# A new cyclic order for all stages of a software-pipelined language-model layer

## The edit

Every entry of `SCHEDULE` gets a new place and new stage numbers; the pieces themselves stay as they are. The order allows for the durations that stores, gathers and spreads have in the trace. The numbers that the program derives from the list (which bank holds what, and the counts to wait for) follow it. Some lines of the diff:

```diff
 SCHEDULE = [
...
-    ("dv_ob", 0, -25), ("pe_lora", 0, -8), ("act_d", 0, -30), ("dv_scan", 0, -24), ("sp_spread", 10, -14),
...
-    ("gp_kv", 8, -33), ("act_mx0", 0, -28), ("pe_agT", 0, -7), ("dv_scan", 14, -24),
+    ("dv_mus", 1, -29), ("pe_bs", 0, -11), ("act_yT", 1, -36), ("gp_kv", 5, -36), ("dv_scan", 5, -30),
+    ("sp_spread", 11, -15), ("pe_agT", 0, -9), ("act_v", 1, -34), ("dv_gate", 1, -30), ("gp_kv", 6, -36),
+    ("dv_agl", 0, -28), ("pe_mus", 1, -10), ("act_c", 1, -34), ("dv_mus", 2, -29), ("sp_spread", 12, -15),
+    ("gp_kv", 7, -36), ("pe_lora", 0, -9), ("dv_lora", 0, -28), ("act_mx0", 0, -33), ("dv_mus", 3, -29), ("gp_add", 0, -35),
+    ("pe_proj", 0, -10), ("act_f", 0, -36), ("dv_lora", 1, -28), ("sp_spread", 13, -15), ("pe_mus", 2, -10),
...
+    ("sp_spread", 9, -14), ("act_k", 0, -33), ("pe_mus", 0, -9), ("dv_on", 0, -30), ("gp_gather", 0, -33),
+    ("dv_gate", 0, -29), ("act_v", 0, -33), ("pe_zr", 1, -9), ("dv_scan", 4, -29), ("sp_spread", 10, -14),
+    ("gp_kv", 4, -35), ("act_yT", 0, -35), ("pe_red", 0, -10), ("dv_mus", 0, -28),
 ]
```

More of the change, by code:

```diff
@@ L45 @@
 SCHEDULE = [
-    ("dv_scan", 15, -25), ("pe_zr", 1, -9), ("act_f", 0, -32), ("gp_kv", 9, -34), ("dv_prod", 6, -25),
-    ("sp_spread", 9, -14), ("pe_proj", 0, -9), ("act_c", 0, -30), ("dv_prod", 7, -25), ("gp_add", 1, -33),
-    ("dv_ob", 0, -25), ("pe_lora", 0, -8), ("act_d", 0, -30), ("dv_scan", 0, -24), ("sp_spread", 10, -14),
-    ("gp_bonus", 0, -34), ("pe_bs", 0, -10), ("dv_ob", 1, -25), ("act_f", 1, -32), ("dv_out", 0, -26), ("gp_kv", 10, -34),
-    ("pe_mus", 1, -9), ("act_z", 0, -29), ("dv_zl", 0, -23), ("sp_spread", 11, -14), ("pe_w2", 0, -9), ("dv_out", 1, -26),
@@ new lines @@
+    ("sp_spread", 11, -15), ("pe_agT", 0, -9), ("act_v", 1, -34), ("dv_gate", 1, -30), ("gp_kv", 6, -36),
+    ("dv_agl", 0, -28), ("pe_mus", 1, -10), ("act_c", 1, -34), ("dv_mus", 2, -29), ("sp_spread", 12, -15),
+    ("gp_kv", 7, -36), ("pe_lora", 0, -9), ("dv_lora", 0, -28), ("act_mx0", 0, -33), ("dv_mus", 3, -29), ("gp_add", 0, -35),
+    ("pe_proj", 0, -10), ("act_f", 0, -36), ("dv_lora", 1, -28), ("sp_spread", 13, -15), ("pe_mus", 2, -10),
+    ("dv_scan", 6, -30), ("gp_gate", 0, -37), ("act_f", 1, -36), ("dv_scan", 7, -30), ("pe_wo", 0, -12), ("act_d", 0, -34),
@@ new lines @@
+    ("gp_kv", 8, -36), ("dv_zg", 0, -29), ("sp_zg", 0, -14), ("pe_w2", 0, -10), ("dv_mus", 4, -29), ("act_sq", 0, -35),
+    ("gp_kv", 9, -36), ("dv_scan", 8, -30), ("pe_wo", 1, -12), ("dv_prod", 2, -30), ("sp_spread", 14, -15),
+    ("act_store", 0, -36), ("gp_kv", 10, -36), ("pe_xT", 0, -9), ("dv_mus", 5, -29), ("act_z", 0, -33), ("dv_scan", 9, -30),
+    ("pe_xT", 1, -9), ("gp_kv", 11, -36), ("dv_h2", 0, -31), ("sp_spread", 15, -15), ("act_rg", 0, -35), ("pe_mus", 3, -10),
+    ("dv_h2", 1, -31), ("gp_add", 1, -35), ("act_th", 0, -34), ("dv_prod", 3, -30), ("pe_proj", 1, -10), ("dv_mus", 6, -29),
@@ new lines @@
+    ("sp_spread", 0, -14), ("gp_bonus", 0, -36), ("act_zr", 0, -33), ("pe_mus", 4, -10), ("dv_scan", 10, -30),
+    ("dv_mus", 7, -29), ("act_c", 2, -34), ("gp_add", 2, -35), ("pe_pv", 0, -10), ("dv_prod", 4, -30),
+    ("sp_spread", 1, -14), ("act_y", 0, -35), ("pe_red", 1, -11), ("dv_scan", 11, -30), ("gp_kv", 12, -36),
+    ("dv_scan", 12, -30), ("act_zr", 1, -33), ("pe_yT", 0, -12), ("dv_mus", 8, -29), ("gp_add", 3, -35),
+    ("sp_spread", 2, -14), ("pe_yT", 1, -12), ("act_th", 1, -34), ("dv_mus", 9, -29), ("gp_kv", 13, -36),
@@ new lines @@
+    ("dv_scan", 13, -30), ("pe_pv", 1, -10), ("act_agT", 0, -32), ("dv_prod", 5, -30), ("sp_spread", 3, -14),
+    ("pe_ffn", 0, -12), ("gp_kv", 14, -36), ("act_bs", 0, -34), ("dv_yl", 0, -31), ("dv_yl", 1, -31), ("pe_ffn", 1, -12),
+    ("act_c", 3, -34), ("gp_kv", 15, -36), ("dv_scan", 14, -30), ("sp_spread", 4, -14), ("pe_red", 2, -11),
+    ("dv_scan", 15, -30), ("act_t2", 0, -33), ("gp_delta", 0, -34), ("dv_prod", 6, -30), ("pe_red", 3, -11),
+    ("act_s1", 0, -32), ("dv_prod", 7, -30), ("sp_spread", 5, -14), ("gp_add", 4, -35), ("pe_fT", 0, -12),
@@ new lines @@
+    ("dv_ob", 0, -30), ("act_c", 0, -33), ("dv_ob", 1, -30), ("pe_fT", 1, -12), ("gp_mix0", 0, -34), ("act_n1", 0, -32),
+    ("dv_out", 0, -31), ("sp_spread", 6, -14), ("pe_proj", 4, -10), ("dv_out", 1, -31), ("gp_kv", 0, -35),
+    ("act_ew", 0, -33), ("dv_scan", 0, -29), ("pe_z", 0, -9), ("dv_scan", 1, -29), ("sp_spread", 7, -14), ("gp_kv", 1, -35),
+    ("act_xT", 0, -32), ("pe_var", 0, -11), ("dv_ruk", 0, -29), ("act_s2", 0, -35), ("dv_prod", 0, -29), ("gp_sq", 0, -36),
+    ("pe_pg", 0, -10), ("dv_scan", 2, -29), ("sp_spread", 8, -14), ("act_xT", 1, -32), ("pe_zr", 0, -9), ("gp_kv", 2, -35),
@@ L76 @@
+    ("dv_zl", 0, -28), ("act_n2", 0, -35), ("dv_scan", 3, -29), ("pe_pg", 1, -10), ("gp_kv", 3, -35), ("dv_prod", 1, -29),
+    ("sp_spread", 9, -14), ("act_k", 0, -33), ("pe_mus", 0, -9), ("dv_on", 0, -30), ("gp_gather", 0, -33),
+    ("dv_gate", 0, -29), ("act_v", 0, -33), ("pe_zr", 1, -9), ("dv_scan", 4, -29), ("sp_spread", 10, -14),
+    ("gp_kv", 4, -35), ("act_yT", 0, -35), ("pe_red", 0, -10), ("dv_mus", 0, -28),
 ]
```

## The computation

```python
h = W[x] + A[x] @ B                                        # embedding, 512 wide
y = layernorm(h); delta = shift(y) - y
z = tanh((y + delta * mu_x) @ Wx1).reshape(.., 5, 32)
mr, mw, mk, mv, mg = einsum('blnr,nrd->blnd', z, Wx2)
r = (y + delta * mr) @ Wr
w = tanh((y + delta * mw) @ Ww1) @ Ww2 + bw
k = (y + delta * mk) @ Wk; v = (y + delta * mv) @ Wv; g = (y + delta * mg) @ Wg
decay = exp(-exp(w))
for t in range(1024):                                      # S: 8 x 16 per head
    kv = k[t] x v[t]
    o[t] = r[t] . (S + bonus * kv)
    S = S * decay[t] + kv
h = h + (groupnorm(o) * gn_w + gn_b) * silu(g) @ Wo
h = h + layernorm(h) @ binarise(W_ffn).T + bias
```

## Baseline

| | |
|---|---|
| median of 3 runs | 1772.49 us (1766.19 to 1786.18) |
| the profiled execution | 1761.06 us, its span 1759.3 us |
| mean granted TensorE clock | 0.975 of full speed |
| TensorE busy | 1604.5 us |
| VectorE busy | 1517.1 us |
| GpSimd busy | 1394.2 us |
| ScalarE busy | 1069.3 us |
| store of a block, median from issue to landing | 5.1 us |
| gather of half a block, median from issue to landing | 5.9 us |

### Profiler output for the unedited kernel

The page is one execution under the profiler, slowest core; times in us unless marked ns, Lnnn a source line. Parts: engine busy times, 40 slices in busy tenths (PEclk is TensorE's granted clock), DMA queues, the critical chain, the costliest instruction groups (busy, mean ns, idle before and its releaser), DMA issues.

```text
span 1759.3 us, 28164 instructions
## 1 busy us (share of the span) xinstructions
PE 1604.5 (91%) x9504; PEld 1220.0 (69%) x9504; DVE 1517.1 (86%) x2358; ACT 1069.3 (61%) x2121; POOL 1394.2 (79%) x978
## 2 busy tenths in 40 slices
PE   2889999999999999999999999999899999999974
PEld 1667767777777777777777777677777777777752
DVE  4399989899998989899889998899889989899991
ACT  4346765666666666566666666566566656566443
POOL 4588888788888888888878888888878888878750
PEclk9899999999999999999999999999999999999997
DMA  7343445544445554344555444555434455534440
GB/s 254 69 97 73 99 110 125 118 101 87 93 102 125 125 113 101 79 97 111 125 125 110 90 90 97 114 124 125 105 70 93 107 125 125 112 81 93 92 92 24
DMA packets 169453, 184.50 MB, mean 105 GB/s; under 512 B 19424, under 2 KB 154208, under 8 KB 169184
## 3 DMA queue, kind: packets, MB, share of 16 engines
q1 hardware_dynamic: 155488, 144.95, 40.2%
q0 software_dynamic: 5120, 20.98, 4.4%
q10 hardware_dynamic: 8704, 16.78, 2.6%
HBM read 29.53 MB, written 16.78 MB: 26 GB/s over the span
## 4 chain that ended last, share of the span: by engine, by line
PE 55%; DMA 20%; POOL 7%; DVE 6%; issue 5%; ACT 3%; SPq 3%; POOLq 0%; DVEq 0%; ACTq 0%
PE W L882 20%; PE W L1047 12%; DMA h<-in_tok,idx_u 10%; DMA out_h<-h 5%; DMA vB<-vT 4%; PE O L1031 4%; PE W L968 4%; PE W L954 4%; POOL kv L432 3%; PE W L1060 3%; SPq L352 3%; PE W L889 3%; DVE state L829 2%; PE W L1019 2%; PE W L1011 2%
## 5 line engine op out<-in xcount | busy, mean ns | idle before, releaser
L829 DVE TENSOR_TENSOR_SCAN state<-DK,state,kv 128x256 f32<-128x256 f32 x1024 | 697.0, 731 | 19.3 <-POOL kv L432 17.6
L432 POOL TENSOR_TENSOR kv<-vB,kT 128x512 f32<-128x512 f32 x512 | 647.7, 1278 | 50.0 <-DMA vB<-vT 42.5
L422 POOL TENSOR_TENSOR mx<-mx,xT 128x1024 f32<-128x1024 f32 x160 | 349.2, 2183 | 82.1 <-DVE mx L803 82.1
L839 DVE TENSOR_TENSOR state<-state,R 128x1024 f32<-128x1024 f32 x256 | 302.9, 1203 | 0.0
L803 DVE TENSOR_TENSOR mx<-W,delta 128x512 f32<-128x512 f32 x320 | 212.5, 681 | 52.8 <-PE W L954 47.0
L1047 PE MATMUL W<-wo_s,yT 128*128 128x512 f32 x512 | 233.5, 600 | 8.6 <-POOL yT L454 8.0
L882 PE MATMUL W<-mx,wg_s 128*128 128x256 f32 x1024 | 232.5, 380 | 0.0
L882 PE MATMUL W<-mx,wv_s 128*128 128x256 f32 x1024 | 226.2, 379 | 0.0
L882 PEld LDWEIGHTS W<-mx,wg_s 128*128 128x128 f32 x1024 | 192.9, 191 | 26.0 <-issue 0.8
L882 PEld LDWEIGHTS W<-mx,wv_s 128*128 128x128 f32 x1024 | 192.1, 190 | 24.9
L1047 PEld LDWEIGHTS W<-wo_s,yT 128*128 128x128 f32 x512 | 98.6, 198 | 103.8 <-issue 92.9
(11 more groups left out here) (111 smaller groups left out, 2901.3 us busy)
## 6 DMA issues: line engine op xcount, KB each, us to landing
vB<-vT SPq DMA_DIRECT2D x1024, 128.0 KB, 3.3
out_h<-h ACTq DMA_DIRECT2D x32, 512.0 KB, 5.1
zs<-zs SPq DMA_DIRECT2D x32, 64.0 KB, 2.5
state<-in_wx SPq DMA_DIRECT2D x1, 1280.0 KB, 9.1
wv_s<-in_wv SPq DMA_DIRECT2D x1, 1024.0 KB, 17.3
state<-in_w_ffn_t SPq DMA_DIRECT2D x1, 1024.0 KB, 22.1
state<-in_w_ffn SPq DMA_DIRECT2D x1, 1024.0 KB, 25.7
h<-in_tok,idx_u POOLq DMA_INDIRECT x64, 5.9
```

What stands on the lines that cost most here:

```text
L422: nc.gpsimd.tensor_tensor(m, m, xT[:, n.off % 2, :, 1:TB + 1], ALU.add).then_inc(p_add, 1)
L432: nc.gpsimd.tensor_tensor(kv[:, v % KVRING, :, :], vB[:, u % VRING, :, :], kT[:, j.off % 2, :, :], ALU.mult)\
L829: ins = nc.vector.tensor_tensor_scan(state[:, v, hh, 1:TB + 1], d_t[:, hh, :], kv[:, v % KVRING, hh, :], state[:, v, hh, 0:1], ALU.mult, A ...
L839: nc.vector.tensor_tensor(s, s, R[:, :].rearrange("p (m a t) -> p m a t", m=1, a=HH).to_broadcast([P, 2, HH, TB]), ALU.mult)\
```

## Expected

TensorE was taken as the bound (busy 91%, VectorE 86%). Removing 2.37 us of wait less 0.9 us of new waits nets 1.45 us for 31 blocks, 45 us: 1772.5 to about 1728 us, range 1690 to 1772 us.

## Timing with the edit

New time over old: 0.966, so faster.

The new order takes 1711.79 us (median of 4 runs, 1710.52 to 1715.92) against 1769.45 us of the kernel before on the same chip (median of 4, 1766.19 to 1786.18). The ratio is 0.966 with a 95% interval of 0.9595 to 0.9724: faster, by about 58 us. The span of the profiled execution is 1714.1 us.

A forecast was written before the change was run, and what follows sets the result against it.

The forecast's parts named there:

- the wait goes nearly whole: At the turn of the gathered rows, TensorE's 2.37 us wait per block for the gather was expected to nearly vanish.
- The price of z: Shift-rank projection z, moved ahead of the gathered rows' turn: taken as 16 matmuls of a projection, 3.62 us.
- The sum "over 4 us": Between FFN end and the rows' turn: z, zr1, one head reduction and bonus sum give rows over 4 us more.
- The new waits: Between the turn and the low-rank product only mus1 (0.82 us) remains; estimated 0.9 us per block of new waits.
- the sum: Net gain on TensorE's path: 2.37 us of wait removed less 0.9 us of new waits, 1.45 us per block.
- start and end stay as they are, and 31 blocks gain: Pipeline start and end were to stay unchanged, with the net 1.45 us gained in 31 blocks, 45 us.
- The strongest way to the other side: Three short hand-overs each open about 1 us: 3 us against 2.37 us per block, about 1792 us; slower, chance 0.16.

## Afterwards

### Why the prediction was right, and where its terms were off

The forecast was 1728 us, a gain of 45 us. The medians gained 58 us, and the two traced executions, which the account below can follow, 45 us. **The main cause is that TensorE stopped waiting for the gathered rows of the next block: 2.37 us on average in each period of 51.90 us before, none after.** The runs show it from both sides. In the old order, with most stores left out so that the gather could start sooner, the time fell from 1773.9 to 1708.9 us with that wait cut to 0.89 us, and the same change to the new order, where there is no such wait, gave only 11.6 us. In the new order, with the gather alone issued 5.3 us later, the wait came back with 3.19 us per block, and the time rose from 1711.8 to 1834.2 us.

TensorE's account per block, from 300 to 1550 us, comes from these rows by windows (busy time of PE first, the granted clock third from the end), of the kernel before and of the new order:

```profile
300.00:1550.00 1250.00, 1189.93 (x7144) 909.76 (x7143) 1128.50 (x1759) 798.28 (x1589) 1046.02 (x723) 0.99 0.49 106
```

```profile
300.00:1550.00 1250.00, 1222.36 (x7419) 943.80 (x7418) 1187.98 (x1823) 828.49 (x1648) 1089.11 (x749) 1.00 0.50 110
```

The same rows of the new order with the later gather and of the old order with 28 stores left out, each under the row of its turns, which gives the period:

```profile
L898 PE MATMUL W<-ident,h x25: 327/475/477, 300.7 to 1608.5; 128*128 128x128 f32 x25
300.00:1550.00 1250.00, 1175.48 (x6831) 892.76 (x6831) 1095.23 (x1678) 762.75 (x1520) 1003.36 (x690) 0.94 0.46 101
```

```profile
L900 PE MATMUL W<-ident,h x25: 327/328/329, 335.4 to 1532.9; 128*128 128x128 f32 x25
300.00:1550.00 1250.00, 1225.05 (x7435) 940.39 (x7434) 1172.99 (x1831) 829.11 (x1650) 1089.74 (x753) 1.00 0.47 99
```

The busy share times the period is the busy time per block, and the rest is idle time:

| | period, us | TensorE busy | TensorE idle | granted clock |
|---|---|---|---|---|
| old order | 51.90 | 0.952 x 51.90 = 49.41 | 2.49 | 0.99 |
| new order | 50.09 | 0.978 x 50.09 = 48.98 | 1.11 | 1.00 |
| new order, gather later | 54.49 | 0.940 x 54.49 = 51.24 | 3.25 | 0.94 |
| old order, 28 stores left out | 49.90 | 0.980 x 49.90 = 48.90 | 1.00 | 1.00 |

- **That the wait goes nearly whole** was right, and for the reason given: TensorE has more work between the FFN's last transposes and the turn of the rows, 16.93 us after 12.83 us. In the old order, with z and zr1 alone put there, the wait fell to 0.27 us per block.
- **The price of z** was wrong. It was put at 16 matmuls and 3.62 us, like a full projection; the trace has 8 rows of it and 1.89 us. The sum "over 4 us" held all the same, 16.93 - 12.83 = 4.1 us, because zr1, the head reduction and the bonus sum, which it had not priced, made up the rest.
- **The new waits** were estimated at 0.9 us per block, at the low-rank product behind the turn. Their place was wrong, as that product does not wait, and so it is luck that their size was about right, 1.0 us. The second x transposes wait 0.8 us until VectorE has added the output projection, and the second mixing product 0.2 us until it has read the gate, both for a PSUM bank to come free.
- **The clock was missing from the sum.** In the old order 7 of the 25 waits from 300 to 1650 us were followed by a stretch at half clock. The windows of one block of the old order show it, behind a turn at 1117.9 us that had waited 2.58 us:

```profile
1115.00:1117.00 2.00, 0.30 (x2) 0.00 (x0) 1.81 (x4) 1.25 (x3) 2.00 (x2) 1.00 0.81 266
1117.00:1119.00 2.00, 1.12 (x9) 0.92 (x11) 0.38 (x2) 0.49 (x2) 2.00 (x3) 1.00 1.03 246
1119.00:1121.00 2.00, 2.00 (x16) 1.05 (x12) 1.27 (x2) 0.39 (x1) 2.00 (x2) 0.61 0.79 125
1121.00:1123.00 2.00, 2.00 (x8) 1.00 (x5) 0.69 (x3) 0.76 (x2) 2.00 (x2) 0.53 0.29 75
1123.00:1125.00 2.00, 2.00 (x12) 1.83 (x12) 1.59 (x4) 1.23 (x5) 0.36 (x1) 1.00 0.67 112
```

  TensorE's busy time per block fell by 49.41 - 48.98 = 0.43 us with the same instructions, and the granted clock rose from 0.99 to 1.00. So the true sum is 1.38 us less idle time and 0.43 us less busy time, 1.81 us per block, where 1.45 us had been forecast.
- **That start and end stay as they are, and 31 blocks gain** was half right. The end kept its 171 us, but the start became 5.2 us longer, and 28 periods gained, 50.2 us together. That the traces then differ by just the 45 us of the forecast is luck: a larger gain per block met fewer blocks and a longer start.
- **The strongest way to the other side**, three hand-overs of 1 us each, did not come: of these three only VectorE's adds to the output projection opened, with 0.8 us. But it was no idle fear. In the old order with z and zr1 alone put ahead of the turn, two hand-overs from VectorE opened with 1.53 us per block, and that kernel had little more than half of the gain (1739.7 us against 1773.9 us). So the later turn removes the wait, and the rest of the new order is what keeps the new waits small.

Not isolated is how much each other piece of the new order adds; no run took them one by one. The 11.6 us that the stores cost in the new order beside the gather were not traced further than the shorter wait for VectorE's add.

### What to carry to other kernels

When an engine waits for a transfer that cannot start earlier, put work that is ready ahead of the transfer's user. Count the whole chain (here the last add, the store, the buffer's release, the gather) against the work between its ends, and leave some time to spare, as a transfer's duration varies. In the new order the gather took 3.6 to 7.5 us from issue to landing, so the 2.0 us to spare were no luxury. Then look where the moved pieces land in every ring that is taken in order, the PSUM banks here: one moved piece cost 0.86 us per block there. A wait of TensorE costs more than its length once the clock falls behind it.

### What the runs showed of the hardware

That the loss grows faster than the wait was not expected. Waits of at most 1.5 us at the turn (mean 0.89 us) left the granted clock at 1.00 in the old order without stores. Waits of 2.37 us on average lowered it after 7 of 25, to 0.99 over the stretch, and waits of 3.19 us on average after all 23, to 0.94. The length of the wait alone does not decide it: in the old order half clock followed a wait of 2.20 us and did not follow one of 2.83 us, and with z and zr1 put ahead of the turn it once followed two waits of 0.86 and 0.99 us (0.53 from 1210 to 1213 us). With the gather issued later, TensorE's busy time per block rose by 51.24 - 48.98 = 2.26 us, about as much as its idle time did (3.25 - 1.11 = 2.14 us). The Trainium skill, "TensorE: Matmul & The Clock Gate", section "HAM oscillation — how this bites in real kernels", tells of the same pattern in a matmul kernel: a wait for DMA in each turn of the loop puts the clock back to half, and each turn pays for it anew. The trace of the run with the later gather agrees, with 0.53 and 0.62 of full clock in the two windows behind such a wait.
